# Eleven one-hot tables, pair rows through DRAM, and an unrolled order in a DLRM top tower

**Profile.** How to read it: one execution, slowest core, us unless ns; L and a number is a source line. 1 busy time by engine, 2 the same in 40 slices (tenths; PEclk the granted TensorE clock), 3 DMA queues, 4 the chain that set the end, 5 groups by cost and what they waited for, 6 DMA issues and landing times.

```text
span 729.4 us, 14555 instructions
## 1 busy us (share of the span) xinstructions
PE 419.5 (58%) x6264; PEld 376.7 (52%) x6264; DVE 202.0 (28%) x219; ACT 243.7 (33%) x518; POOL 278.2 (38%) x297
## 2 busy tenths in 40 slices
PE   1645174462927639185481935729376392844887
PEld 1544062451917529184471935629265381844887
DVE  2455042160312504124040431404213061230213
ACT  1341061160603506044160531506133070420863
POOL 7617707235071441705326062350715417063000
PEclk9696575685867959577595875959668595675999
DMA  5452132021020210202111020210202102011000
GB/s 156 163 159 57 51 99 69 23 55 44 20 69 13 62 36 26 68 4 69 29 47 50 0 76 22 54 43 15 72 11 65 32 15 53 4 45 25 4 2 3
DMA packets 21271, 34.81 MB, mean 48 GB/s; under 512 B 8370, under 2 KB 10930, under 8 KB 21241
## 3 DMA queue, kind: packets, MB, share of 16 engines
q0 software_dynamic: 9216, 18.89, 10.3%
q1 hardware_dynamic: 11881, 15.46, 7.0%
q10 hardware_dynamic: 144, 0.01, 0.0%
HBM read 34.33 MB, written 0.01 MB: 47 GB/s over the span
## 4 chain that ended last, share of the span: by engine, by line
PE 49%; issue 38%; DMA 5%; ACT 5%; DVE 2%; SPq 1%; ACTq 0%; DVEq 0%
PE op L672 15%; PE gp L726 15%; PE wp L681 9%; DMA idx_hot<-in_ids_hot 5%; PE tp L696 4%; PE wp L767 2%; ACT pairs L507 2%; ACT embT L507 1%; PE wp L802 1%; SPq L264 1%; ACT hotT L507 1%; PE wp L672 1%; DVE pairs L390 0%; DVE hot L411 0%; DVE embT L440 0%
## 5 line engine op out<-in xcount | busy, mean ns | idle before, releaser
L350 POOL DMA_INDIRECT emb<-in_tbl,idx x288 | 277.2, 963 | 385.3 <-DMA idx<-in_ids 287.3
L726 PE MATMUL gp<-embT 128*32 128x27 f32 x4096 | 111.3, 209 | 261.2 <-issue 260.3
L726 PEld LDWEIGHTS gp<-embT 128*32 128x32 f32 x4096 | 81.1, 125 | 293.0 <-issue 290.5
L411 DVE TENSOR_TENSOR hot<-ip,row 125x2048 fp32r<-125x2048 f32 x56 | 127.8, 2289 | 244.3 <-PE op L672 186.2
L672 PE MATMUL op<-hot,tab_hi 125*128 125x256 f32 x480 | 138.9, 319 | 26.0 <-DVE tab_lo L422 14.0
L507 ACT ACTIVATE gram<-gp 128x432 f32<-128x432 f32 x32 | 30.2, 945 | 333.8 <-PE gp L726 333.8
L672 PE MATMUL op<-hot,tab_lo 125*128 125x256 f32 x480 | 133.4, 308 | 0.0
L672 PEld LDWEIGHTS op<-hot,tab_hi 125*128 125x128 f32 x480 | 105.3, 219 | 29.0 <-issue 25.3
L672 PEld LDWEIGHTS op<-hot,tab_lo 125*128 125x128 f32 x480 | 105.3, 219 | 0.7 <-issue 0.7
L507 ACT ACTIVATE embT<-tp 128x512 f32<-128x512 f32 (+1 forms) x80 | 87.0, 1192 | 0.7 <-PE tp L696 0.5
L475 DVE TENSOR_TENSOR pairs_lo<-wp,pairs_hi 117x512 fp32r<-117x512 f32 (+1 forms) x14 | 7.2, 552 | 146.4 <-ACT pairs_hi L507 146.4
(11 more groups left out here) (136 smaller groups left out, 442.1 us busy)
## 6 DMA issues: line engine op xcount, KB each, us to landing
idx_hot<-in_ids_hot SPq DMA_DIRECT2D x32, 256.0 KB
emb<-in_tbl,idx POOLq DMA_INDIRECT x288
emb<-in_dense SPq DMA_DIRECT2D x16, 64.0 KB
h<-in_tbl SPq DMA_DIRECT2D x2, 500.0 KB
gram<-in_tbl SPq DMA_DIRECT2D x2, 500.0 KB
embT<-in_tbl SPq DMA_DIRECT2D x2, 500.0 KB
emb<-in_tbl SPq DMA_DIRECT2D x2, 500.0 KB
h<-in_W_top SPq DMA_DIRECT2D x1, 512.0 KB
```

Of the source, the lines that this page charges most:

```text
L350: nc.gpsimd.indirect_dma_start(emb[t][:, f, :], None, tables[f - 1], bass.IndirectOffsetOnAxis(ap=idx[t][:, f - 1:f], axis=0),).then_inc(s ...
L411: nc.vector.tensor_tensor(hot[k % 2][:, :, :], indices.unsqueeze(1).broadcast_to([VP, VC, N]), row[0:VP, :].unsqueeze(2).broadcast_to([VP, ...
L726: last = nc.tensor.matmul(gp[b][32 * j:32 * j + 32, q * F:(q + 1) * F], embT[:, t, at:at + 32], embT[:, t, at:at + F], start=True, stop=True)
```

**Timings so far.**

| | before |
|---|---|
| timed, median of 3 runs | 425.71 us (422.17 to 426.38) |
| profiled execution, span | 729.4 us |
| TensorE matmul busy in the profiled span | 419.5 us (58%) |
| VectorE, ScalarE, GpSimd busy | 202.0, 243.7, 278.2 us |
| mean granted TensorE clock | 0.729 |
| DRAM read | 34.33 MB |

**Computes.**

```python
e = jnp.stack([tbl_f[ids[:, f]] for f in range(26)], axis=1)   # 2048 x 26 x 128, fp32
c = jnp.concatenate([dense[:, None, :], e], axis=1)            # F = 27 vectors a sample
inter = jnp.einsum('bfd,bgd->bfg', c, c)[:, iu, ju]            # 351 pairs f < g
h = jnp.concatenate([dense, inter, dense], axis=1)             # 607
h = jnp.maximum(h @ W_top1 + b_top1, 0)                        # 512
h = jnp.maximum(h @ W_top2 + b_top2, 0)                        # 256
y = h @ W_top3                                                 # 2048 x 1
```

**Modification.** Eleven tables are looked up by one-hot instead of eight, so 15 are gathered. The indices of the gathered tables are loaded once, and the dense vectors come transposed from DRAM. A look-up's result goes from PSUM straight into embT by ScalarE, and VectorE makes a one-hot with eight compares from SBUF instead of one from PSUM. Each unit's gram is written to a DRAM buffer and read back by 27 DMAs as pair rows, in place of V, the copies and Z. Bias 1 becomes a row of the pair weights. The gram steps stand between the layers of the unit before, then come all look-ups and transposes of the next unit. Every engine's program is written out for all eight units.

```diff
-ONE_HOT = 8
+ONE_HOT = 11
+STEP, ROWS_OF_CHUNK = 13, 9
...
+        T_AFTER = {0: (0, 0), 1: (0, 1), 2: (0, 2), 3: (0, 3), 5: (1, 0), 6: (1, 1), 7: (1, 2), 8: (1, 3)}
+        FLOAT_AFTER = {1: 2, 3: 3, 5: 4, 7: 5}
+        PAIRS_AFTER, PAIRS_AFTER_FIRST = 7, 10
...
+            def write_gram(u):
+                for b in range(2):
+                    sp.wait_ge(gp_free[b], (u + 1) * TILES)
...
+                sp.dma_start(scratch[:, 0:F, :], gram[:, :, :]).then_inc(s_scratch, 16)
+                sp.dma_start(scratch[:, F:FX, :], gram[:, 0:STEP, :]).then_inc(s_scratch, 16)
+
+            def read_pairs(u):
+                wait(sp, pairs_cut, u)
+                sp.wait_ge(s_scratch, (u + 1) * 32)
+                for f in range(F):
+                    c, at = f // ROWS_OF_CHUNK, f % ROWS_OF_CHUNK * STEP
+                    sp.dma_start(pairs[at:at + STEP, c, :].rearrange("p (j r) -> p j r", r=R),
+                                 scratch.rearrange("(j f) g r -> f g j r", f=32)[f, f + 1:f + 1 + STEP, :, :]
+                                 ).then_inc(s_pairs[c], 16)
...
+            for u in range(U):
+                if u + 1 < U:
+                    load_chunk((u + 1) * NC + 3)
+                    load_dense(u + 1)
+                write_gram(u)
...
+                read_pairs(u)
+                if u + 1 < U:
+                    if u:
+                        load_chunk((u + 1) * NC + 4)
+                        load_chunk((u + 1) * NC + 5)
+                    for c in range(3):
+                        load_chunk((u + 2) * NC + c)
...
+            def make_hot(v, k):
...
+                if n >= 2:
+                    dve.wait_ge(op_full[n % 2], (n - 2) // 2 + 1)
+                dve.wait_ge(idx_float, m + 1)
+                ids_of = idx_hot[m % RS][0:VP, k % 2 * N:(k % 2 + 1) * N]
+                for c in range(VC):
+                    last = nc.vector.tensor_scalar(hot[n % 2][:, c, :], ids_of, float(c), None, ALU.is_equal)
...
             def looked_up(v, k):
                 n = v * NX + k
-                act.wait_ge(op_full, n + 1)
-                copy(hotT[:, k, :], o_bank(v, k)[:, 0:N]).then_inc(op_free, 1)
+                act.wait_ge(op_full[n % 2], n // 2 + 1)
+                copy(embT[:, :, 0:P * F].rearrange("p t (b f) -> p t b f", f=F)[:, :, :, NV + 1 + k],
+                     op[n % 2][:, 0:N].rearrange("p (t b) -> p t b", b=P)).then_inc(op_free[n % 2], 1)
...
+            for u in range(U):              # TensorE
+                grams(u, 0, 0)
+                if u:
+                    layer_1(u - 1, 0)
+                grams(u, 0, 1)
+                if u:
+                    layer_1(u - 1, 1)
+                grams(u, 1, 0)
+                if u:
+                    layer_2(u - 1)
+                grams(u, 1, 1)
+                if u + 1 == U:
+                    layer_3(u - 1)
+                    break
+                for k in range(NX):
+                    look_up(u + 1, k)
+                    if k in T_AFTER:
+                        turn(u + 1, *T_AFTER[k])
+                if u:
+                    layer_3(u - 1)
+            layer_1(U - 1, 0)
+            layer_1(U - 1, 1)
+            layer_2(U - 1)
+            layer_3(U - 1)
```

More of the change, by code:

```diff
@@ L31, in dlrm_tower_kernel @@
     P = 128
-    D = dense.shape[1]
-    B = dense.shape[0]
+    D = dense.shape[0]
+    B = dense.shape[1]
     NX = len(tables_hot)
-    NGV = len(tables) + 1
-    F = NGV + NX
+    NV = len(tables)
+    F = NV + NX + 1
     J, Q = QUADS, 32
@@ L40, in dlrm_tower_kernel @@
     U = B // N
-    GROUPS = [range(g, min(g + 4, NGV)) for g in range(0, NGV, 4)]
+    GROUPS = [range(g, min(g + 4, NV)) for g in range(0, NV, 4)]
     NG = len(GROUPS)
@@ L46, in dlrm_tower_kernel @@
     ZP = NP // ZC
-    OFF = [f * (F - 1) - f * (f - 1) // 2 for f in range(F)]
     H1, H2 = w_top1.shape[1], w_top2.shape[1]
@@ L52, in dlrm_tower_kernel @@
     VP = V // VC
-    T_STEPS = [(0, 1), (2, 3), (4,)]
-    ORDER = [("V", 0), ("T", (0, 2)), ("O", 0), ("V", 1), ("O", 1), ("V", 2), ("G", (0, 0)), ("C", (0, 0)), ("Z", 0), ("O", 2),
[3 rows of a table removed]
[L65 to L92, removed]
+    VA = VP // 16 * 16
+    NC = (NX + 1) // 2
+    RS = 3
+    FX = F + STEP
+    assert STEP * F == NP and ROWS_OF_CHUNK * STEP == ZP and TILES * NG % 2 == 0 and V == VC * VP
+    assert M1 == 4 and M2 == 2 and U * N == B and U > 3 and NG == 4
+    PIECES = 6
     ctx = ExitStack()
@@ L143, in dlrm_tower_kernel, with flat @@
         w3 = sb_("w3", [P, M2])
-        b1 = sb_("b1", [P, M1])
         b2 = sb_("b2", [P, M2])
         ident = sb_("ident", [P, P])
+        def flat(ap):
+            return ap if len(ap.shape) == 2 else ap.rearrange("p a b -> p (a b)")
+        stage = [flat(gram[:, :, :])[:, 0:VC * D], flat(emb[1][:, 0:8, :]), flat(emb[1][:, 8:16, :])]
+        STAGE_OF = [0, 1, 2, 0, 1, 2, 0, 2, 0, 2, 0]
+        EMB1_FREE = [max(k for k in range(NX) if STAGE_OF[k] == s) + 1 for s in (1, 1, 2, 2)]
+        piece = [flat(h2[:, :, :]), flat(pairs[:, :, :])[:, 0:H1]]
+        assert VC * D <= F * R and NX <= len(STAGE_OF) and M2 * N == H1 and NV == 15
         def bank(name):
@@ L151, in dlrm_tower_kernel @@
         tp = [bank(f"tp{i}") for i in range(2)]
-        op = bank("op")
-        ip = bank("ip")
+        op = [bank(f"op{i}") for i in range(2)]
         gp = [bank(f"gp{i}") for i in range(2)]
@@ L159, in dlrm_tower_kernel @@
         s_pad = sem("s_pad")
+        s_ones = sem("s_ones")
         s_rowi = sem("s_rowi")
         s_less_row = sem("s_less_row")
[L162 to L166, removed]
-        s_small = sem("s_small")
[L168 to L173, removed]
+        s_stage = [sem(f"s_stage{s}") for s in range(3)]
+        s_piece = [sem(f"s_piece{s}") for s in range(2)]
+        s_sum = sem("s_sum")
+        tab_hi_done = sem("tab_hi_done")
+        tab_lo_done = sem("tab_lo_done")
+        w_hi_done = sem("w_hi_done")
+        w_lo_done = sem("w_lo_done")
+        s_small = sem("s_small")
+        s_idx = sem("s_idx")
+        s_dense = sem("s_dense")
+        s_emb = [[sem(f"s_emb{t}_{g}") for g in range(NG)] for t in range(TILES)]
+        s_idx_hot = [sem(f"s_idx_hot{s}") for s in range(RS)]
+        idx_float = sem("idx_float")
         hot_made = sem("hot_made")
-        op_full = sem("op_full")
-        op_free = sem("op_free")
-        hot_moved = sem("hot_moved")
+        op_full = [sem(f"op_full{b}") for b in range(2)]
+        op_free = [sem(f"op_free{b}") for b in range(2)]
         tp_full = [sem(f"tp_full{b}") for b in range(2)]
@@ L181, in dlrm_tower_kernel @@
         gp_free = [sem(f"gp_free{b}") for b in range(2)]
-        wp_full = [sem(f"wp_full{b}") for b in range(2)]
-        wp_free = [sem(f"wp_free{b}") for b in range(2)]
+        s_scratch = sem("s_scratch")
+        s_pairs = [sem(f"s_pairs{c}") for c in range(ZC)]
+        pairs_hi_done = sem("pairs_hi_done")
+        pairs_cut = sem("pairs_cut")
         dense_hi_done = sem("dense_hi_done")
-        h1_half = sem("h1_half")
         dense_cut = sem("dense_cut")
-        pairs_cut = sem("pairs_cut")
@@ L204, in dlrm_tower_kernel @@
-        h2_dve = sem("h2_dve")
+        h2_done = sem("h2_done")
         l3_full = sem("l3_full")
         y_done = sem("y_done")
-        TU = TILES * NG // 2
-        GU = TILES
-        WU = NB // 2
+        s_out = sem("s_out")
         def wait(eng, semaphore, value):
-            if not isinstance(value, int) or value > 0:
+            if value > 0:
                 eng.wait_ge(semaphore, value)
[L218 to L244, removed]
+        def number(u, t, g):
+            return (u * TILES + t) * NG + g
@@ L246, in dlrm_tower_kernel @@
+        assert NC == 6 and NC % RS == 0
         block = ctx.enter_context(nc.Block())
@@ new lines, in load_table, with load_piece @@
+            def load_table(k):
+                s = STAGE_OF[k]
+                wait(sp, tab_lo_done, max([i + 1 for i in range(k) if STAGE_OF[i] == s], default=0))
+                rows = tables_hot[k].rearrange("(p c) d -> p (c d)", c=VC)
+                for part in (slice(0, VA), slice(VA, VP)):
+                    sp.dma_start(stage[s][part, :], rows[part, :]).then_inc(s_stage[s], 16)
+            def load_piece(i):
+                if i >= 2:
+                    sp.wait_ge(w_lo_done, i - 1)
+                if i < ZC:
+                    sp.dma_start(piece[i % 2][0:ZP, :], w_top1[D + i * ZP:D + (i + 1) * ZP, :]).then_inc(s_piece[i % 2], 16)
+                    if i == ZC - 1:
+                        sp.dma_start(piece[i % 2][ZP:ZP + 1, :], b_top1).then_inc(s_piece[i % 2], 16)
+                elif i < ZC + 2:
+                    k = 2 * (i - ZC)
+                    sp.dma_start(piece[i % 2].rearrange("p (k n) -> p k n", n=H2),
+                                 w_top2[k * P:(k + 2) * P, :].rearrange("(k p) n -> p k n", p=P)).then_inc(s_piece[i % 2], 16)
+                else:
```

(325 more changed lines are left out.)

531 lines of the change are left out of this document (80 added, 451 removed), and 3 rows, old and new, of the table ORDER.

**Effect.** The edit cost 11.9% of the run time.

The change takes 475.12 us (median of 4 runs, 473.67 to 479.2) against 425.22 us (4 runs, 422.17 to 426.38); the ratio is 1.1185, 95% interval 1.1119 to 1.1251. Its profiled span is 473.0 us, so unlike that of before it stands for the timed runs.

A forecast was written before the change was run, and what follows sets the result against it. The prediction took TensorE's own stream with its waits as the bound: 425.7 us, plus 4 of added work, 6 at the start and 8 at the end, less 42 of waits, gave 402 us, range 380 to 435.

The forecast's parts named there:

- the bound of the kernel before: Kernel before: TensorE's own stream, with its waits, was taken as the bound, about 46 us for each of seven units.
- the sum: Whole kernel: 425.7 + 4 + 6 + 8 - 42 = 402 us.
- The gain of 6 us a unit: TensorE's waits in each unit: 6 of 9 us expected to go, 42 us in all.
- The work: TensorE's stream per unit: three more look-ups less the dropped transposes, net about +0.5 us, or +4 us in seven units.
- The start: Loading at the start: 1.5 MB more of tables at 160 GB/s, less 0.4 MB of gathers, +6 us.
- The open round trip at the end: After the last unit's grams: the DRAM write and read-back stands open at the very end, +8 us.
- The way to slower: SyncE's 27 pair reads precede index chunks, ScalarE stops in order, look-ups stall some 6 us a unit: 444 us; slower 0.20.

**Why the prediction was wrong.**

The forecast was 402 us, faster; the kernel takes 475 us. Two steps failed: the forecast took TensorE for the bound of the kernel before, and its sum counted no wait for the index chunks behind the reads. With the chunks moved ahead in the queue the kernel takes 425.8 us, so of the 73 us between forecast and measurement 49 are that wait's and 24 the rest of the sum's.

**The main cause is the order of SyncE's DMA queue.** The pair rows come back from DRAM by 27 reads a unit, each 0.42 us of issue, behind the gram's write; the index chunks (the indices for two one-hot tables each) that the last look-ups need stood behind all of them, and ScalarE, VectorE and TensorE stopped for the chunk in turn. TensorE waited 5.6 us a unit for its one-hot, and ran 1.6 us a unit longer at a lower clock (43.1 us busy at a granted clock of 0.92, against 41.5 at 0.98 without the wait; the first look-up behind a wait took 3.78 us instead of 1.9). With the two chunks put in among the reads, and the pairs cut (split into a high and a low part) two look-ups later, the kernel took 433.1 us instead of 475.1; with one more chunk of the first unit put ahead of that unit's reads, 425.8 us, the time of before. These two steps account for all of the loss. With 24 of the 27 reads left out from the second unit on and nothing moved, it took 425.2 us.

**The step that failed first was the bound of the kernel before.** The prediction said that TensorE's stream with its waits set the 46 us of a unit. It was GpSimd. The group of gathers read 277.2 us busy and 82.9 us of "issue" ahead of 288 gathers; the prediction took the busy time alone, 0.96 us a gather, 35 us a unit, and called the issue gaps the profiler's, since the profiled run was stretched by issue gaps on TensorE. TensorE's gaps were: with the loop of the kernel before written out, which is timed about alike (427.3 us), those of its gram matmuls fell from 260.3 to 8.9 us. GpSimd's were not: they stayed at 86.6 us. With its gap a gather takes 1.25 us, and 36 take 45 us of a 45.5 us unit. With six gathers a unit left out, the kernel before took 410.6 us and a unit 42.1.

The Trainium skill, in "Perfetto Trace Analysis", section "What 'DMA-bound' means", lists the issuing engine's own sequencer among the bounds, seen as a track solid with DMA slices. The traces agree in part: before, GpSimd issued without a break, but its track was not solid, 0.95 us of slice and 0.30 us of gap; after, SyncE's was solid for the 11.3 us of the reads in a unit of about 49, and cost what stood behind them.

**The gain of 6 us a unit was mis-sized.** It was to come from 9 us of waits, a unit of 46 us less 37 us of matmuls. In the kernel before, with the loop written out, TensorE was busy 40.4 us (242.4/6) of a 45.5 us unit, so 5.1 us were there to be had. With the queue mended a unit takes 43.3 us, a gain of 2.2 us, 13 us over six units, and TensorE is busy 41.5 of them: the floor was near. The work grew by 1.1 us in these busy times, where the sum had 0.5. Moving three tables from GpSimd to TensorE trades a 45 us bound for one of 43.

**The start and the end.** The start was put at +6 us and measured +1.2. The open round trip at the end was put at +8 us; TensorE stood 19.8 us for it (9.3 us with three reads instead of 27), so it costs more than twice that. The last stretch grew by 1.1 us all the same, because the change also took work away there: TensorE was busy 38.9 us of it before and 26.5 us after.

**A term that was missing: the first unit, +13 us.** Its reads wait until the weights that are staged in their buffer are cut (101 us, 26 us behind the gram's write), and the first index chunk of the third unit stood behind them, so that the second unit's grams waited 11.7 us.

**The way to slower was named with the right mechanism** (27 reads ahead of the index chunks, ScalarE stopping in order, some 6 us a unit; measured 5.6, or 7.1 with the slower clock) and given one chance in five, with no reason why the wait should be hidden. Its 444 us fell short because it started from the 402 us that the false bound had given and left the first unit out. It could have been reckoned in part: each plain load on that queue read 0.33 us of issue in the trace of before, so 27 issues come to 9 us. The chunk is needed some 19 us behind the grams; the write (4.5 us) and the way from the chunk's issue to its look-up (6.3 us), which bring the sum past that, are known from the changed kernel's trace.

The Trainium skill says in "DMA: Bandwidth & Descriptors", section "Anatomy of one DMA — SWDGE (gpsimd) path", that a semaphore wait is served by the issuing sequencer ahead of dispatch and the DMA engines do not wait. That section is on GpSimd's DMAs; SyncE's queue behaves so in this trace: behind the write's issue at 239.31 us it issued nothing until the write had landed at 243.83, then the reads, and the chunk at 255.19, right behind the 27th read at 254.77.

Left open: why cutting the first three look-ups to two matmuls shortened the later units by 1.2 us each.

**What to carry to other kernels.**

An engine's period is its busy time plus the issue gaps between its instructions: divide the sum by the units and hold it against the timed unit before calling another engine the bound. A wait can cost more than its length: here 5.6 us of it lengthened a unit by 7.1, by the lower clock behind it. A queue with many small DMAs needs the same reckoning as an engine, and what the next stage waits for must stand ahead of what may come late (here 475 us against 426). When the profile of a loop is stretched, write the loop out and profile that.

**What was not expected of the hardware.**

The same kernel with its hardware loop and with the loop written out is timed alike (425.4 and 427.3 us), but the profiled span is 729.4 us with the loop and 428.2 us without: in the loop TensorE's gram matmuls had 260.3 us of issue gaps, written out 8.9 us. The gaps belonged to the profiled loop. An issue on SyncE's queue of a 13 KB read in 256-byte rows takes 0.37 to 0.38 us plus 0.04 us to the next, about as long as that of an 864 KB write (0.33 us): the number of DMAs, not their bytes, filled the queue.
